# The expert stage of a routed layer: 89 tiles written out, five row buffers, and a copy moved from VectorE to GpSimd

### Which function is being tuned?

```python
def _L0_ffn_ref(x, Ws, bs, W1, b1, W2, b2):
    xt = x.reshape(-1, d)
    logits = xt @ Ws + bs
    probs = jax.nn.softmax(logits, axis=-1)
    routes = jnp.argmax(probs, axis=-1)
    prob_max = jnp.max(probs, axis=-1)
    h = jax.nn.gelu(jnp.einsum('td,edf->etf', xt, W1) + b1[:, None, :], approximate=False)
    y = jnp.einsum('etf,efd->etd', h, W2) + b2[:, None, :]
    out = jnp.take_along_axis(y, routes[None, :, None], axis=0)[0]
    out = out * prob_max[:, None]
    return out.reshape(b, s, d)
```

### Which lines change?

`XB` = 5 row buffers `xr` in place of 4, and all 89 tiles are written out for every engine, without a loop. The first bias `b1` lies behind the first weights of each expert, so that one DVE copy brings both (`bc` is gone). The indirect store reads its row numbers in `xr` itself (`oi` is gone). DVE writes `z` once, and POOL copies its last 64 features (`repeat`); PE's turn waits for that copy (`z_twice`). `NB` = 4 stays for all other buffers.

```diff
+XB = 5
+WB = WE + FC
 
         @block.sync
+            for i in range(N):
+                first = sp.value_load(late["tb"][0:1, i:i + 1], min_val=0, max_val=XROWS - 128)
+                if i >= XB:
+                    sp.wait_ge(o_ok, i - XB + 1)
+                    sp.wait_ge(sent[(i - XB) % NB], 16 * ((i - XB) // NB + 1))
+                sp.dma_start(xr[i % XB][:], dr["xs"][bass.ds(first, 128), :]).then_inc(x_in[i % XB], 16)
 
         @block.gpsimd
-            def send(i, j, use):
-                pool.wait_ge(o_ok, i + NB + 1)
-                hold(pool, tickp)
-                pool.indirect_dma_start(out, bass.IndirectOffsetOnAxis(ap=oi[j][:, 0:1], axis=0), ob[j][:], None,
-                                        bounds_check=bound, oob_is_err=False).then_inc(sent[j], 16)
-
-            steps(pool, send)
+            def repeat(i):
+                pool.wait_ge(z_ok, i + 1)
+                pool.tensor_copy(z[i % NB][:, D:D + KR], z[i % NB][:, KT:D]).then_inc(z_twice, 1)
+
+            repeat(0)
+            repeat(1)
+            for i in range(N):
+                if i + 2 < N:
+                    repeat(i + 2)
+                pool.wait_ge(o_ok, i + 1)
+                pool.indirect_dma_start(out, bass.IndirectOffsetOnAxis(ap=xr[i % XB][:, ROW - 1:ROW].bitcast(I32), axis=0),
+                                        ob[i % NB][:], None, bounds_check=bound, oob_is_err=False
+                                        ).then_inc(sent[i % NB], 16)
 
         @block.vector
                 dve.tensor_scalar(z[j][:, 0:D], x[:, 0:D], x[:, D:D + 1], x[:, D + 1:D + 2],
                                   ALU.subtract, ALU.mult).then_inc(z_ok, 1)
-                dve.tensor_scalar(z[j][:, D:D + KR], xr[j][:, KT:D], xr[j][:, D:D + 1], xr[j][:, D + 1:D + 2],
-                                  ALU.subtract, ALU.mult).then_inc(z_ok, 1)
-                dve.tensor_copy(oi[j][:], xr[j][:, ROW - 1:ROW].bitcast(I32))
-                dve.tensor_copy(bc[j][:], b1[:, bass.ds(ex * FC, FC)]).then_inc(wc_ok, 1)
-                dve.tensor_copy(wc[j][:], w1[:, bass.ds(ex * WE, WE)]).then_inc(wc_ok, 1)
+                dve.tensor_copy(wc[i % NB][:], w1[:, bass.ds(ex[i] * WB, WB)]).then_inc(wc_ok, 1)
+            for i in range(N):
+                if i + 1 < N:
+                    stage_weights(i + 1)
+                if i + 2 < N:
+                    expert(i + 2)
+                    normal(i + 2)
+                if i >= 1:
+                    finish(i - 1)
+            finish(N - 1)
 
         @block.tensor
-            def turn(i, j):
-                pe.wait_ge(z_ok, 2 * i + 2)
-                pe.wait_ge(zt_ok, i + 1)
-                hold(pe, tick_t)
+            def turn(i):
+                pe.wait_ge(z_twice, i + 1)
+                if i >= 1:
+                    pe.wait_ge(zt_ok, i)
+            for i in range(N):
+                hidden(i)
+                if i + 1 < N:
+                    turn(i + 1)
+                if i >= 1:
+                    second(i - 1)
+            second(N - 1)
```

More of the change, by code:

```diff
@@ L1672, in project_route @@
         mu, rs = keep["mu"], keep["rs"]
-        w1, w2, b1, b2 = late["w1"], late["w2"], late["b1"], late["b2"]
+        w1, w2, b2 = late["w1"], late["w2"], late["b2"]
+        b1 = w1[:, :].rearrange("p (e f) -> p e f", f=WB)[:, :, WE:WB]
         def groups(eng, body):
@@ L1702, in expert_weights @@
             def expert_weights(e):
-                sp.dma_start(w1[:, bass.ds(e * WE, FF)],
+                sp.dma_start(w1[:, bass.ds(e * WB, FF)],
                              w1v[bass.ds(e, 1), 0:KT, :].rearrange("e p f -> (e p) f")).then_inc(wl, 16)
@@ L1706, in expert_weights @@
                 for h in range(2):
-                    sp.dma_start(w1[h * KR:(h + 1) * KR, bass.ds(e * WE + FF, FF // 2)]
+                    sp.dma_start(w1[h * KR:(h + 1) * KR, bass.ds(e * WB + FF, FF // 2)]
                                  .rearrange("p (i f) -> p i f", f=128), rest[:, :, h, :]).then_inc(wl, 16)
@@ L1914, in _ @@
             dve.wait_ge(wsum, 1)
-            dve.tensor_copy(b1[:], pb1[:, :])
+            dve.tensor_copy(b1, pb1[:, :].rearrange("p (e c) -> p e c", c=FC))
             link(stt(out=ws[:], in0=pc[0:HD, :].unsqueeze(1).to_broadcast([HD, 2, NEX]), scalar=-1.0 / D, in1=ws[:],
@@ L2061, in sem @@
             return ctx.enter_context(nc.semaphore(name))
-        w1, w2, b1, b2, te = late["w1"], late["w2"], late["b1"], late["b2"], late["te"]
-        xr = [sb(f"xr{j}", [128, ROW]) for j in range(NB)]
+        w1, w2, b2, te = late["w1"], late["w2"], late["b2"], late["te"]
+        xr = [sb(f"xr{j}", [128, ROW]) for j in range(XB)]
         z = [sb(f"z7{j}", [128, D + KR]) for j in range(NB)]
         zt = [sb(f"zt7{j}", [128, 2, 128]) for j in range(NB)]
-        wc = [sb(f"wc{j}", [128, WE]) for j in range(NB)]
+        wc = [sb(f"wc{j}", [128, WB]) for j in range(NB)]
         w2c = [sb(f"w2c{j}", [128, FC, D]) for j in range(2)]
-        bc = [sb(f"bc{j}", [128, FC]) for j in range(NB)]
         ht = [sb(f"ht7{j}", [128, FC, 128]) for j in range(NB)]
@@ L2072, in experts @@
         yb = [sb(f"yb{j}", [128, D]) for j in range(NB)]
-        oi = [sb(f"oi{j}", [128, 1], I32) for j in range(NB)]
         pz = ctx.enter_context(nc.psum_tensor("pz7", [128, 2, 512], F32))[:, :, 0:D - KR].rearrange(
@@ L2077, in experts @@
         py = [bank(nc, ctx, f"py7{h}", [128, D]) for h in range(2)]
-        x_in = [sem(f"x7_in{j}") for j in range(NB)]
+        x_in = [sem(f"x7_in{j}") for j in range(XB)]
         z_ok = sem("z7_ok")
+        z_twice = sem("z7_twice")
         turned = sem("t7")
@@ L2136, in _, with expert @@
         def _(act):
[L2137 to L2140, removed]
-                               ).then_inc(zt_ok, 1)
[L2143 to L2154, removed]
+            def expert(i):
+                return act.value_load(te[0:1, i:i + 1], min_val=0, max_val=NEX - 1)
@@ new lines, in take, with hidden @@
+            def take(i):
+                act.wait_ge(turned, 2 * i + 2)
+                if i >= NB:
+                    act.wait_ge(hid, 10 * (i - NB) + 10)
+                act.activation(zt[i % NB][:, :, :].rearrange("p k (h t) -> p h k t", h=2), pz[:, :, :, :], ACT.Copy
+                               ).then_inc(zt_ok, 1)
+            def hidden(i, chunks, ready):
+                act.wait_ge(hid, 10 * i + ready)
+                for c in chunks:
+                    act.activation(ht[i % NB][:, c, :], ph[c % 4][:, c // 4, :], ACT.Gelu,
+                                   bias=wc[i % NB][:, WE + c:WE + c + 1]).then_inc(act_ok, 1)
@@ L2156, in _ @@
             act.activation(ht[0][:, 0, 0:1], keep["ident"][:, 0:1], ACT.Gelu)
-            act.sem_inc(hid, 20)
             act.wait_ge(keep["wl"], WLOADS)
-            take(0, 0)
-            steps(act, body)
+            take(0)
+            ex = expert(0)
+            for i in range(N):
+                if i >= 2:
+                    act.wait_ge(y_ok, 2 * (i - 2) + 2)
+                act.copy(w2c[i % 2][:], w2[:, :, bass.ds(ex * D, D)]).then_inc(act_ok, 1)
+                hidden(i, (0, 1), 8)
+                if i < N - 1:
+                    take(i + 1)
+                hidden(i, (4, 5), 8)
+                hidden(i, (2, 3), 10)
+                if i < N - 1:
+                    ex = expert(i + 1)
@@ L2172, in finish @@
[L2172 to L2177, removed]
-                dve.tensor_copy(oi[j][:], xr[j][:, ROW - 1:ROW].bitcast(I32))
-                dve.wait_ge(y_b, 2 * i + 3)
+            ex = {}
@@ new lines, in expert, with normal @@
+            def expert(i):
+                ex[i] = dve.value_load(te[0:1, i:i + 1], min_val=0, max_val=NEX - 1)
+            def normal(i):
+                x, j = xr[i % XB], i % NB
+                dve.wait_ge(x_in[i % XB], 16 * (i // XB + 1))
+                if i >= NB:
+                    dve.wait_ge(turned, 2 * (i - NB) + 2)
+                dve.tensor_scalar(z[j][:, 0:D], x[:, 0:D], x[:, D:D + 1], x[:, D + 1:D + 2],
+                                  ALU.subtract, ALU.mult).then_inc(z_ok, 1)
@@ L2180, in finish @@
+            def finish(i):
+                x, j = xr[i % XB], i % NB
+                dve.wait_ge(y_ok, 2 * i + 2)
+                dve.tensor_tensor(yb[j][:], py[0][:], b2[:, bass.ds(ex.pop(i) * D, D)], ALU.add).then_inc(y_b, 1)
+                dve.wait_ge(y_b, 2 * i + 1)
                 dve.tensor_tensor(yb[j][:], yb[j][:], py[1][:], ALU.add).then_inc(y_b, 1)
-                dve.wait_ge(y_b, 2 * i + 4)
-                dve.scalar_tensor_tensor(out=ob[j][:], in0=yb[j][:], scalar=xr[j][:, D + 2:D + 3], in1=xr[j][:, 0:D],
+                if i >= NB:
+                    dve.wait_ge(sent[j], 16 * (i // NB))
+                dve.wait_ge(y_b, 2 * i + 2)
+                dve.scalar_tensor_tensor(out=ob[j][:], in0=yb[j][:], scalar=x[:, D + 2:D + 3], in1=x[:, 0:D],
@@ L2200, in _, with stage_weights @@
-            dve.sem_inc(y_ok, 4)
```

(79 more changed lines are left out.)

### Where does the old version spend its time?

One profiled execution on the slowest core, in us unless ns is written; L12 is line 12 of the kernel. 1 busy time (PEld: TensorE's weight loads), 2 busy tenths in 40 slices (PEclk: granted clock), 3 DMA queues, 4 the chain that ended last, 5 costly groups with the idle time before them and its releaser, 6 DMA issues. The chain is left out here.

```text
span 1356.8 us, 35679 instructions
## 1 busy us (share of the span) xinstructions
PE 1141.9 (84%) x11491; PEld 1068.3 (79%) x11491; DVE 790.6 (58%) x2533; ACT 672.6 (50%) x1524; POOL 388.3 (29%) x358
## 2 busy tenths in 40 slices
PE   1398994467489999999999499993899999999998
PEld 1398894244479898898997399983899999999998
DVE  3278978774742625536336277775555656556555
ACT  3265561255552233234233165662666676666665
POOL 6777200000200301103003024555123233332333
PEclk9798997676799999999999799996999999999999
DMA  8766412102511324234233789982111111111110
GB/s 199 180 96 143 121 37 57 37 0 97 246 28 28 81 86 98 60 100 104 65 95 72 222 262 292 301 251 87 35 45 44 44 45 42 45 44 44 45 43 25
DMA packets 166866, 133.72 MB, mean 99 GB/s; under 512 B 78102, under 2 KB 156045, under 8 KB 165489
## 3 DMA queue, kind: packets, MB, share of 16 engines
q1 hardware_dynamic: 152800, 112.22, 30.7%
q0 software_dynamic: 10384, 17.49, 4.2%
q10 hardware_dynamic: 3600, 3.01, 0.8%
HBM read 89.97 MB, written 43.53 MB: 98 GB/s over the span
## 5 line engine op out<-in xcount | busy, mean ns | idle before, releaser
L2238 PE MATMUL ph<-zt,wc 64*128 64x128 f32 x3204 | 202.3, 277 | 9.1 <-DVE wc L2190 7.0
L2128 POOL DMA_INDIRECT out_dram<-ob,oi x89 | 125.9, 1415 | 285.0 <-DVE ob L2182 279.6
L2238 PEld LDWEIGHTS ph<-zt,wc 64*128 64x128 f32 x3204 | 188.9, 189 | 19.5 <-issue 14.0
L2230 PE MATMUL py<-w2c,ht 64*128 64x192 f32 x2136 | 196.7, 329 | 3.0 <-DVE yb L2180 2.5
L2153 ACT ACTIVATE ht<-ph,bc 128x128 f32<-128x128 f32 x534 | 158.4, 382 | 60.9 <-PE ph L2238 60.9
L1494 PE MATMUL pa<-wi,xn 96*85 96x96 f32 (+1 forms) x2048 | 183.8, 245 | 2.5 <-POOL mc L1346 2.5
L1494 PEld LDWEIGHTS pa<-wi,xn 96*85 96x85 f32 (+1 forms) x2048 | 178.7, 153 | 3.4 <-POOL mc L1346 2.8
L2230 PEld LDWEIGHTS py<-w2c,ht 64*128 64x128 f32 x2136 | 173.3, 187 | 7.6 <-issue 3.0
L346 PE MATMUL ps_y<-wg,xt 128*112 128x192 f32 x672 | 127.3, 343 | 28.7 <-DVE yg L436 28.7
L1357 POOL TENSOR_TENSOR bd<-rr,mc 128x656 f32<-128x656 f32 x48 | 61.6, 1284 | 289.0 <-PE pb L1512 171.9
L1368 DVE COPY x<-pa 85x384 f32<-85x384 f32 x100 | 55.4, 554 | 144.0 <-PE pa L1494 142.5
(11 more groups left out here) (319 smaller groups left out, 1827.6 us busy)
## 6 DMA issues: line engine op xcount, KB each, us to landing
y<-yd SPq DMA_DIRECT2D x41, 384.0 KB, 5.3
gp<-kd SPq DMA_DIRECT2D x48, 246.0 KB, 2.8
xr<-xs SPq DMA_DIRECT2D x89, 98.0 KB, 1.9
yd<-yt SPq DMA_DIRECT2D x56, 144.0 KB, 1.9
hb<-h SPq DMA_DIRECT2D x41, 192.0 KB, 5.6
yd<-yt SPq DMA_DIRECT2D x40, 192.0 KB, 2.1
xg<-in_x SPq DMA_DIRECT2D x48, 112.0 KB
xg<-in_x SPq DMA_DIRECT2D x16, 294.0 KB
```

The lines of the kernel that those rows point to most:

```text
L2128: pool.indirect_dma_start(out, bass.IndirectOffsetOnAxis(ap=oi[j][:, 0:1], axis=0), ob[j][:], None, bounds_check=bound, oob_is_err=False). ...
L2230: m = pe.matmul(py[h][:], ht[j][r, k, :], w2c[j % 2][r, k, :], start=(k == 0), stop=(k == FC - 1))
L2238: return pe.matmul(ph[c % 4][:, c // 4, :], wc[j][r, f:f + 128], zt[j][r, part, :], start=start, stop=stop, skip_group_check=True)
```

### How long did it take before?

| | before |
|---|---|
| time, median of 3 | 1358.29 us (1356.61 to 1362.52) |
| the profiled execution | 1358.53 us, span 1356.8 us |
| PE busy over the span | 1141.9 us (84%) |
| PE busy, 1140 to 1160 us | 19.67 of 20 us, granted clock 1.00 |
| DVE busy, same stretch | 11.67 of 20 us |
| ACT busy, same stretch | 13.50 of 20 us |
| POOL busy, same stretch | 6.47 of 20 us |

### What was predicted before the run?

PE nearly always busy, but a ring through the xr load paced tiles at 4.5 us. With the copy behind the store, 3.8 + 0.15 + 2.0, taken as 5.9 us, adds 120 us over 86 tiles: 1478 us, range 1430 to 1525.

### Did it help?

Slower: a run takes 7.5% more time than it did.

| | before | after |
|---|---|---|
| time, median | 1358.94 us (1356.61 to 1362.52, 4 runs) | 1462.61 us (1456.81 to 1463.58, 4 runs) |
| profiled span | 1356.8 us | 1461.9 us |
| first yb add to last yb add (88 tiles apart) | 962.4 to 1352.2: 4.43 us a tile | 964.6 to 1457.9: 5.61 us a tile |

The ratio is 1.0752, 95% interval 1.0715 to 1.0788. Nearly all of it lies in the expert stage: in the profiled executions the 88 steps from tile to tile take 493.3 - 389.8 = 103.5 us more (1.18 us each), and the medians differ by 103.7 us.

The account below looks back on a forecast made before the run.

Parts of the forecast that it names:

- a ring through the row loads: Expert stage before: waits run from ob (DVE) to the load of xr, to z, back to ob; 4.5 us a tile.
- The copy stands behind the store, and the store behind py: GpSimd in order: copy for tile i+2 waits behind tile i-1's store, which needs ob and so py of i-1.
- From py's end to the turn 3.8 us: Expert stage after: 3.19 + 0.2 + 0.3 + 0.1 = 3.8 us from py's end to PE's turn, instead of 2.0.
- Store 1.2 us, copy 0.3 us: GpSimd: store from 2.21 to 3.19 us after py's end, plus 0.2 for a slower store; then copy 0.3 us.
- Turn 0.15 us and py 2.0 us: PE's part of the tile after the wait for the copy: turn 0.15 us, then py matmuls 2.0 us.
- The sum: Expert stage tile: 3.8 + 0.15 + 2.0 = 5.95 us, taken as 5.9; 1.4 us over 4.5 on 86 tiles, 120 us.
- The other side: GpSimd's store does not hold back the copy; tile falls to PE's 4.15 us, about 1330 us; faster by over 0.5%: 0.10.

### Why was the prediction right in its direction and range?

The change made the kernel 7.5% slower, 1358.9 to 1462.6 us, and the main cause is the order of two pieces of work on GpSimd. The copy of z for tile i+2 is issued behind the indirect store of tile i-1, which waits for that tile's result; PE needs the copy before it can go on to the next result. With the same copy issued one tile earlier, and nothing else changed, the kernel took 1331.6 us: 131 us were in that order, and PE's idle time ahead of its turn (110 us in the stage after the change) fell to nothing. The rest of the change, with the second z back on DVE, made the kernel 27 us faster than it was.

- **PE nearly always busy, paced by a ring through the row loads, 4.5 us a tile.** Right in size: 4.43 us a tile on average before, and with the second z back on DVE and the rest of the change kept, 4.13 us and a ratio of 0.9806 to the kernel before. The prediction allowed up to 0.35 us a tile for this; 0.3 us came (26.7 us in all), but only where the copy does not stand in the way. That the row loads set the pace is read from the chain of waits of the kernel before; no run changed the loads alone. That the fifth buffer takes the wait for the load away was wrong: with the second z on DVE, DVE still waited 50.2 us for row loads, against 62.5 us before.
- **The copy stands behind the store, and the store behind py.** Right, and shown three ways: the timeline (py's end, ob, store, copy, turn without a break), the early copy (the wait goes), and the kernel before with the copy moved (1564 us, no other part of the change in it, but one more semaphore increment ahead of the copy).
- **From py's end to the turn 3.8 us.** Too long: 3.29 us were measured. The step that was mis-sized is the 2.21 us from py's end to the store's start, read in the kernel before; after the change it is 1.74 us. The kernel before had a semaphore increment between the wait and the store, and the diff took it away. With the increment put back into the changed kernel the store started 0.82 us after ob, without it 0.28 us. The prediction took the 2.21 us over as they stood, where half a microsecond was an instruction that the diff deletes.
- **Store 1.2 us, copy 0.3 us.** Measured 1.25 and 0.26 us. The copy alone is cheap: DVE needed 0.31 us for the same 64 columns in the kernel before. The Trainium skill, "GPSIMD Engine Reference", section "4.1 Engine selection", has GpSimd at roughly line rate for operations with one input; these two numbers agree.
- **Turn 0.15 us and py 2.0 us.** Measured 0.17 and 2.17 us, 0.2 us more a tile than the sum had, against the 0.5 us that it had too much from py's end to the turn.
- **The sum.** 1.4 us more on 86 tiles, 120 us, was forecast; it was 5.61 - 4.43 = 1.18 us on 88, 104 us. The errors partly cancelled: 0.5 us too much up to the turn, 0.2 us too little behind it, and a tile of the kernel before taken as 4.5 us where the average is 4.43. That left 1478 us against 1463 us; the first error alone is worth 0.5 x 88 = 45 us, so part of the closeness is luck.
- **The other side, that the store would not hold back the copy (about 1330 us).** It did hold it back: after the change all 86 copies that stand behind a store began within 0.02 us of the end of its record. The figure is what a copy that stands ahead of the store gives, 1331.6 us.

### What carries over to other kernels?

When work moves to another engine, ask where in that engine's order it lands, not only whether the engine is idle: GpSimd was busy a third of the time before the change (6.47 of 20 us), and the moved 0.26 us cost 131 us because what stood ahead of it waited for the result of a later step. Lay the orders of all engines side by side for one tile and look for a piece that the bottleneck engine needs soon and that stands behind a wait for the bottleneck engine's own output. Here the cure was to issue it one tile earlier, which the four z buffers allow. And read a gap in a trace together with the instructions in it: those that a diff deletes take their time with them.

### What did the hardware show that was not expected?

- One semaphore increment on GpSimd between a wait and an indirect store delays the store by 0.54 us (median over the 89 stores 0.82 against 0.28 us after ob's end, in two kernels that differ by that increment alone). An increment ahead of the copy behind a store showed no delay: in the kernel before with the copy moved, the copy still began at the end of the store's record (1069.69 against 1069.71).
- The length of the store's record goes with what DVE does: 1.25 us where DVE's 128x1158 copy in SBUF runs over its first 0.39 us, and 0.97 to 1.00 us in all 89 stores of the kernel with the increment, where the copy ended before it. In the same way GpSimd's 128x64 copy, 0.26 us in the loop, took 0.70 us at the start of the stage, when such a DVE copy ran over its first 0.61 us (kernel after):

```profile
952.51 0.76 DVE L2187 COPY wc<-w1e 128x1158 f32 x1
952.66 0.70 POOL L2109 COPY z<-z 128x64 f32<-128x64 f32 x1 [4.88 <-DVE z L2169]
```

The Trainium skill, "SBUF — State Buffer", section "🔬 SBUF: two separate sides", has it that DVE in a two-port mode, such as a float32 copy within SBUF, locks GpSimd out of a shared pair of ports, descriptor writing included. Both pairs of numbers go that way, but both are longer by less than the overlap: 0.25 us for 0.39 us, and 0.45 us for 0.61 us.

- With PE idle for 1.9 to 2.2 us in nearly every tile of 6.3 to 6.6 us (the kernel before with the copy moved), py took 3.6 to 3.9 us in 16 of 89 tiles, with a granted clock of 0.56 in the one read out. With PE idle for 1.28 us in each tile of 5.63 us (the kernel after) the clock stayed at 1.00, but for one tile: there PE had idled 2.20 us ahead of the turn, py took 3.85 us, and the granted clock from 1142 to 1147 us was 0.66.
